# A first operand stack made by TensorE with selection matrices instead of a DMA trip through DRAM

**Trace summary.** How to read it: one execution, slowest core, us unless ns; L and a number is a source line. 1 busy time by engine, 2 the same in 40 slices (tenths; PEclk the granted TensorE clock), 3 DMA queues, 4 the chain that set the end, 5 groups by cost and what they waited for, 6 DMA issues and landing times.

```text
span 503.6 us, 8334 instructions; the slowest of 8 cores (497.0 to 503.6 us)
## 1 busy us (share of the span) xinstructions
PE 454.6 (90%) x2962; PEld 358.0 (71%) x2962; DVE 352.1 (70%) x820; ACT 303.5 (60%) x621; POOL 115.3 (23%) x105
## 2 busy tenths in 40 slices
PE   7758999898999989999998799999899999999990
PEld 6635566465889866889877456566588877889880
DVE  1659778577467665677875988887746773668876
ACT  4238989786366234646754798998745433645642
POOL 1000301001482172110317320000139542001101
PEclk9879999899999999999998999999999999999995
DMA  7889888968800100004179656940420000000002
GB/s 204 270 249 235 230 217 229 265 169 246 261 0 2 62 2 0 1 2 151 39 211 232 142 175 159 225 154 1 138 94 1 1 0 1 1 0 2 0 1 83
DMA packets 31352, 56.12 MB, mean 111 GB/s; under 512 B 2176, under 2 KB 12416, under 8 KB 31232
## 3 DMA queue, kind: packets, MB, share of 16 engines
q1 hardware_dynamic: 31312, 55.60, 40.6%
HBM read 44.06 MB, written 15.73 MB: 119 GB/s over the span
## 4 chain that ended last, share of the span: by engine, by line
PE 67%; DVE 14%; issue 5%; ACT 5%; DMA 5%; POOL 4%; SPq 1%; POOLq 0%; DVEq 0%; ACTq 0%
PE bank L780 12%; PE bank L918 10%; PE bank L757 8%; PE bank L907 7%; PE bank L950 7%; PE bank L736 5%; PE bank L721 3%; PE bank L680 3%; PE bank L739 2%; PE bank L838 2%; PE bank L852 2%; DVE masked L1516 2%; DMA stk<-qk_parts 2%; DMA pT<-in_x_turned 2%; DVE stats L1328 2%
## 5 line engine op out<-in xcount | busy, mean ns | idle before, releaser
L1516 DVE CUSTOM_DVE_ANT_0 masked<-bank,mask 128x512 f32<-128x512 f32 x128 | 85.6, 686 | 35.9 <-PE bank L907 34.4
L1170 ACT ACTIVATE probs<-masked,nmax 128x512 f32<-128x512 f32 x128 | 91.6, 717 | 31.3 <-DVE nmax L1516 31.1
L918 PE MATMUL bank<-ident,probs 128*128 128x128 f32 x512 | 79.2, 278 | 6.7 <-ACT probs L1170 2.7
L918 PEld LDWEIGHTS bank<-ident,probs 128*128 128x128 f32 x512 | 61.0, 142 | 26.7 <-issue 14.7
L907 PE MATMUL bank<-stk 128*128 128x512 f32 x128 | 62.7, 494 | 11.9 <-DMA stk<-qk_parts 5.7
L1405 DVE TENSOR_TENSOR hid_lo<-hid_z_cat,hid_hi 128x512 fp32r<-128x512 f32 x48 | 38.7, 808 | 41.4 <-ACT hid_z_cat L1080 31.1
L1162 ACT ACTIVATE pT<-bank 128x512 f32<-128x512 f32 x80 | 46.7, 584 | 8.7 <-PE bank L918 7.4
L907 PEld LDWEIGHTS bank<-stk 128*128 128x128 f32 x128 | 24.9, 196 | 34.8 <-issue 21.2
L950 PE MATMUL bank<-pT,vn 128*32 128x256 f32 x512 | 40.5, 394 | 2.7 <-DVE ag L1556 2.7
L1072 ACT ACTIVATE hid_hi<-hid_z_cat,vectors 128x512 fp32r<-128x512 f32 x32 | 23.1, 723 | 32.4 <-PE bank L780 31.7
L757 PE MATMUL bank<-stk,v_hi 128*128 128x512 f32 x128 | 41.4, 404 | 0.0
(11 more groups left out here) (167 smaller groups left out, 1058.9 us busy)
## 6 DMA issues: line engine op xcount, KB each, us to landing
stk<-qk_parts SPq DMA_DIRECT2D x64, 256.0 KB, 6.5
qk_parts<-pT SPq DMA_DIRECT2D x8, 512.0 KB, 7.8
qk_parts<-adjT_raw SPq DMA_DIRECT2D x8, 512.0 KB, 5.4
adjT_raw<-in_adj_turned SPq DMA_DIRECT2D x4, 1024.0 KB, 10.9
v_lo<-whole_V SPq DMA_DIRECT2D x4, 1024.0 KB, 12.2
probs<-in_adj SPq DMA_DIRECT2D x2, 1024.0 KB, 12.5
pT<-in_adj SPq DMA_DIRECT2D x2, 1024.0 KB, 13.1
res<-in_x SPq DMA_DIRECT2D x4, 512.0 KB, 9.8
```

Source lines behind the costliest of these rows:

```text
L918: last = pe.transpose(bank[:, k * P:(k + 1) * P], PR[:, t % PROBS, k * P:(k + 1) * P], ident[:, :])
L1170: act.activation(PR[:, i % PROBS, :], SM[:, i % MASKED, :], ACT.Exp, scale=-1.0, bias=NMAX[:, i % MASKED:i % MASKED + 1], accum_out=RS[:, ...
L1516: dve.tensor_tensor_reduce(SM[:, i % MASKED, :], banks[4 + i % SCORE_BANKS][:, :], MASK[s][:, b, :], -float(HD) ** -0.5, 3.0e38, ALU.add, ...
```

**Old kernel.**

| | before |
|---|---|
| time, median of 3 | 505.44 us |
| time of the profiled execution | 505.52 us |
| its span on the slowest core (core 3) | 503.6 us |
| spans of the 8 cores | 497.0 to 503.6 us |
| PE, DVE, ACT busy | 454.6, 352.1, 303.5 us |
| HBM read, written | 44.06, 15.73 MB |
| share of the chain that ended last: PE, DVE, ACT, DMA | 67%, 14%, 5%, 5% |

**Task.**

```python
q = split_heads(x @ Wq + bq)          # x: (32, 512, 256), 8 heads of 32
k = split_heads(x @ Wk + bk)
v = split_heads(x @ Wv + bv)
scores = jnp.einsum('bhqd,bhkd->bhqk', q, k) / np.float32(np.sqrt(HD))
scores = jnp.where(adj[:, None, :, :] > 0, scores, jnp.float32(NEG))
attn = jax.nn.softmax(scores, axis=-1)
out = jnp.einsum('bhqk,bhkd->bhqd', attn, v)
x = _layernorm(x + (out.transpose(0, 2, 1, 3).reshape(b, n, D_OUT) @ Wo + bo))
# ... three more layers on the same graphs
```

**Modification.** For the first pair's slot 0, heads 0 to 3, the two parts of q and k are no longer spilled and stacked by DMA. VectorE makes four 128x128 selection matrices out of the identity, in the buffer of slot 1's turned adjacency (9 instructions on VectorE). TensorE multiplies them with the parts (two matmuls of 32 rows for each head, 8 for q and 8 for k, with 512 columns), ScalarE copies the four q results from PSUM into `stk`, and VectorE the four k results. The k matmuls reuse the PSUM banks of q, so each waits for ScalarE's copy. The parts of this one stack lie in slot 0's turned adjacency buffer. Slot 1's values of the first pair are projected at tiles 0 and 1 of the stream, and the bias is added to slot 0's values inside the stream too. The broadcast of rows is split: the bias of v (a quarter of the bytes) is loaded ahead, the rest later; the second graph's adjacency is issued before slot 1's spill without any wait.

```diff
+        FIRST = [ADJT[0][:, 2 * w:2 * w + 2, :] for w in range(2)]
+        SEL = [[ADJT[1][:, 0, (2 * w + a) * P:(2 * w + a + 1) * P] for a in range(2)] for w in range(2)]
...
# SyncE
-                sp.dma_start(all_rows[:, :], rows_to_all(rows)).then_inc(rows_loaded, 16)
-                spill(0, 0, 0)
-                stack(0, 0, 0)
+                sp.dma_start(bv_rows, rows_to_all(rows[0:D])).then_inc(bv_loaded, 16)
                 sp.dma_start(ADJ[1], adj_v[1]).then_inc(*adj_loaded[1].step("adj"))
                 spill(0, 1, 0)
                 stack(0, 1, 0)
+                sp.dma_start(all_rows[:, D:N_ROWS], rows_to_all(rows[D:N_ROWS])).then_inc(rows_loaded, 16)
...
# TensorE
                 first_qk(0, 0)
+                pe.wait_ge(sel_made, 17)
+                for w in range(2):
+
+                    pe.wait_ge(*dve_lo.at(0, (0, 0, w)))
+                    for j in range(GH):
+                        if w:
+                            pe.wait_ge(act_sel, j + 1)
+                        rows = slice(j * HD, (j + 1) * HD)
+                        for a in range(2):
+                            last = pe.matmul(ACC[j][:, :], SEL[w][a][rows, :], FIRST[w][rows, a, :], start=a == 0, stop=a == 1)
+                        last.then_inc(pe_sel, 1)
                 first_qk(0, 1)
-                for s in SLOTS:
-                    for half in range(2):
-                        project_v(0, s, s, half)
+                for half in range(2):
+                    project_v(0, 0, 0, half)
...
-                            if i % SEG_TILES == 0:
+                            if it == 1 and i == 0:
+
+                                pe.wait_ge(dve_sel, GH)
+                            elif i % SEG_TILES == 0:
...
-                        if i < 2 and it > 1:
+                        if i < 2:
                             project_v(it, it, 1, i)
...
# ScalarE
                 split_qkv(2)
+                for j in range(GH):
+                    act.wait_ge(pe_sel, j + 1)
+                    act.activation(STK[0][:, 0, j, :], ACC[j][:, :], ACT.Copy).then_inc(act_sel, 1)
                 for w in range(2):
                     hi_part(0, 1, 0, w)
...
# VectorE
                 dve.wait_ge(consts_made, CONSTS)
+                dve.tensor_scalar(ADJT[1][:, 0, :].rearrange("p (v m) -> p v m", m=P),
+                                  ident[:, :].unsqueeze(1).to_broadcast([P, 4, P]), 0.0, None, ALU.mult).then_inc(sel_made, 1)
+                dve.wait_ge(sel_made, 1)
+                for w in range(2):
+                    for a in range(2):
+                        for j in range(GH):
+                            rows = slice(j * HD, (j + 1) * HD)
+                            copies = SEL[w][a][rows, :].rearrange("p (k b q) -> p k b q", k=2, b=2)
+                            dve.tensor_copy(copies[:, a, :, :] if w else copies[:, :, a, :],
+                                            ident[rows, rows].unsqueeze(1).to_broadcast([HD, 2, HD])).then_inc(sel_made, 1)
                 keep_xT(0, 0)
...
                 keep_xT(0, 1)
+                for j in range(GH):
+                    dve.wait_ge(pe_sel, GH + j + 1)
+                    dve.tensor_copy(STK[0][:, 1, j, :], ACC[j][:, :]).then_inc(dve_sel, 1)
                 split_qkv(2)
+                degree_in(0, 0)
                 for w in range(2):
                     lo_part(0, 1, 0, w)
-                degree_in(0, 0)
                 make_mask(0, 0)
-                dve.wait_ge(rows_loaded, 16)
-                for s in SLOTS:
-                    for half in range(2):
-                        values(s, s, half)
+                dve.wait_ge(bv_loaded, 16)
...
-                        if 0 <= i - 1 < 2 and it > 1:
+                        if it == 1 and i < 2:
+                            values(0, 0, i)
+                        if 0 <= i - 1 < 2:
                             values(it, 1, i - 1)
```

More of the change, by code:

```diff
@@ L260, in build, with parts_of @@
         PA = [AG[s][:, :, :].rearrange("p c (b d) -> p (c b) d", d=D) for s in SLOTS]
+        def parts_of(it, s, g, w):
+            return FIRST[w] if (it, s, g) == (0, 0, 0) else STG[g][w]
         TMP = [PT[:, 1, s, :, :] for s in SLOTS]
@@ L281, in build @@
         columns_loaded, rows_loaded = once("columns_loaded"), once("rows_loaded")
+        bv_loaded = once("bv_loaded")
         wo_loaded = once("wo_loaded")
@@ L295, in build @@
         w1_lo, cat_lo = (once(f"{n}_lo_made") for n in ("w1", "w_cat"))
+        sel_made = once("selection_made")
+        pe_sel = once("first_stack_in_psum")
+        act_sel, dve_sel = once("first_q_stacked"), once("first_k_stacked")
         diag_made = once("diagonals_made")
@@ L338, in build @@
         gram_kept = signal("gram_kept", range(7))
-        spilled = [signal(f"spilled{w}", [(s, 1) for s in SLOTS], 16, ahead=[(s, 0) for s in SLOTS]) for w in range(2)]
-        stacked = [[signal(f"stacked{s}{w}", [(1, r) for r in range(4)], 16, ahead=[(0, r) for r in range(4)])
+        spilled = [signal(f"spilled{w}", [(0, 1), (1, 1), (0, 0)], 16, ahead=[(1, 0)]) for w in range(2)]
+        rows_1, rows_0 = ([(g, r) for r in range(4)] for g in (1, 0))
+        stacked = [[signal(f"stacked{s}{w}", rows_1 if s else rows_1 + rows_0, 16, ahead=rows_0 if s else ())
                     for w in range(2)] for s in SLOTS]
@@ L463, in build @@
         work += work_xnT(0) + work_p1(0) + work_qk(0) + work_xnT(1) + work_p1(1)
-        work += work_qk(1) + [(("v at start", s, h), dve_v, (s, h), -s) for s in SLOTS for h in range(2)]
+        work += work_qk(1) + [(("v at start", 0, h), dve_v, (0, h)) for h in range(2)]
         while len(work) % 4:
@@ L477, in v_key @@
         def v_key(turn, s, half):
-            return ("v in stream" if s and turn > 1 else "v at start", s, half)
+            return ("v in stream" if s else "v at start", s, half)
         def ran(it, key):
[L483 to L486, removed]
             if key[0] in ("v1T", "v1_gram"):
@@ L498, in bank_read @@
                 elif work[n][0] is not None and ran(it - back, work[n][0]):
-                    return work[n][1].at(it, work[n][2], back + sum(work[n][3:]))
+                    return work[n][1].at(it, work[n][2], back)
                 else:
@@ L533, in spill @@
                     for w in range(2):
-                        if not (g == 0 and it == 0):
+                        if not (g == 0 and it == 0 or (it, s, g) == (1, 0, 1)):
                             sp.wait_ge(*stacked[s][w].at(it, (1 - g, 3), g))
@@ L1012, in hi_part @@
                 def hi_part(it, s, g, w):
-                    if s:
+                    if s and it:
                         act.wait_ge(*spilled[w].at(it, (0, g)))
                     act.wait_ge(*pe_qk.at(it, (s, g, w)))
-                    act.activation(STG[g][w][:, 0, :], work_bank(("qk", s, g, w))[:, :], ACT.Identity,
+                    act.activation(parts_of(it, s, g, w)[:, 0, :], work_bank(("qk", s, g, w))[:, :], ACT.Identity,
                                    bias=bqk[:, w, g:g + 1]).then_inc(*act_hi.step((s, g, w)))
@@ L1259, in lo_part @@
                     dve.wait_ge(*act_hi.at(it, (s, g, w)))
-                    dve.scalar_tensor_tensor(out=STG[g][w][:, 1, :], in0=work_bank(("qk", s, g, w))[:, :],
-                                             scalar=bqk[:, w, g:g + 1], in1=STG[g][w][:, 0, :],
+                    dve.scalar_tensor_tensor(out=parts_of(it, s, g, w)[:, 1, :], in0=work_bank(("qk", s, g, w))[:, :],
+                                             scalar=bqk[:, w, g:g + 1], in1=parts_of(it, s, g, w)[:, 0, :],
                                              op0=ALU.add, op1=ALU.subtract).then_inc(*dve_lo.step((s, g, w)))
```

**Estimate beforehand.** Ahead of the first score matmul the kernel was taken as bound by a trip through DRAM; 6.5 us sooner, less 2.8 for value work and 0.5 for a spill wait, gives 3.2 us: 502.2 us, range 499.5 to 504.6.

**After the run.** Faster: a run takes 1.1% less time than it did.

| | before | after |
|---|---|---|
| time, median | 505.04 us (4 runs) | 498.6 us (4 runs, 498.05 to 499.89) |
| ratio to before, 95% interval | | 0.9891 [0.9867, 0.9915] |
| the same kernel on a second chip: ratio | 502.3 us | 499.3 us, 0.9943 [0.9922, 0.9965] |
| time of the profiled execution | 505.52 us | 498.45 us |
| its span on the slowest core | 503.6 us (core 3) | 496.6 us (core 0) |

In some executions the cores of one die show a lower granted clock and take longer; medians and ratios leave those out. The kernel became faster on both chips, by 1.1% on the first and by 0.6% on the second.

A forecast was written before the change was run, and what follows sets the result against it.

The forecast's parts named there:

- The start: Ahead of the first score matmul: without the trip through DRAM it starts near 25 us, 6.5 us sooner.
- The parts: Steps ahead of the first score matmul: q stacked near 17 us and k near 18.5 us.
- TensorE's own order: Before the stream: stacking first moves slot 1's projections from 20.1 to some 22 us; 24 value matmuls follow, about 2.8 us.
- The pay-back: In the stream's first tiles: slot 1's value matmuls and four additions, formerly in idle time, cost 2.8 us for both.
- The wait for slot 1's spill: Before the copies of tiles 2 and 3: a likely wait of about half a microsecond.
- Nearly all of it reaches the end, since TensorE leads the chain: From the first score matmul on: nearly all of the 3.2 us sum reaches the end, as TensorE leads the chain.
- The feared way to a slower kernel: Slot 1's spill and stack late behind adjacency loads, second segment still over 7 us, about 507 us; slower by over 0.3%: 0.05.

**Why the prediction was right in direction and short in size.**

**The main cause.** The first score tile no longer waits for a trip through DRAM. In the kernel before, 14.5 us of the chain of waits lay in that trip: high and low parts of q and k were written to DRAM and read back in stack order. TensorE's selection matmuls, with copies by ScalarE and VectorE, now do the same by 19.3 us, and the stream starts 6.9 us sooner (first masked tile at 25.6 us instead of 32.5 us, medians of the 8 cores). Holding the start back by about 6 us with idle work on TensorE, with the traffic still removed, undid the gain: 505.3 us against 501.9 us of the kernel before in the same rounds, of which 2.0 us are an overlap of GpSimd and VectorE that the later start brought about. The earlier start reaches the end only because the same change took 3 MB out of busy DMA queues and issued the load of the second graph's adjacency sooner (in the kernel before the DMA engines are 60% busy or more in each of the first eleven slices of the page; the ninth has a 6). With the 3 MB put back, and the adjacency load behind them, the first tile still came at 25.4 us, but the kernel took 505.2 us against 499.3 us: the later stacks were issued as late as before, after waiting for their spills to land, and the stream stood still for them. With that load late and no traffic added, tile 48, the first of the fourth segment, was masked at 89.7 us, against 86.9 us in the changed kernel and 93.0 us with the traffic. Neither half gives the gain by itself.

**The start, forecast 6.5 us sooner, with the first score matmul near 25 us: right.** Measured 25.0 us, 6.6 us sooner (medians of the 8 cores), and 6.9 us for the first masked tile, as the first score matmuls are also faster. The parts held nearly: q stacked near 17 us (17.1), k near 18.5 us (19.3). The prediction also had TensorE's own order, and no longer the stack, set the start, as the trace shows. The eight 32-row selection matmuls for q were cheap: with 512 columns each they took 0.74 us from first start to last end, where 128-row matmuls with 512 columns start 0.23 us apart at a granted clock of 1.00 and eight would take 2 us. The eight for k took 2.59 us on that core and 2.1 us on others whose clock stayed at 1.00, as each pair waits for ScalarE's copy of q to leave its bank. The Trainium skill, in "TensorE: Matmul & The Clock Gate", section "Part 3: Packing small matmuls — row/col tiling", describes that matmuls in different 32-row strips of the array run at the same time; the trace agrees for this case.

**The pay-back, forecast 2.8 us for the value work moved into the stream: a term that was too large.** Measured 1.7 us: the first eight tiles took 10.95 us instead of 9.25 us. Two effects lie in this number. With the values back ahead of the stream the eight tiles took 8.5 us, so the value work costs 2.4 us there, near the forecast. But the old 9.25 us were 0.7 us longer than these 8.5 us, and beside that stands a low TensorE clock after 4.7 to 8.9 us of idle time: the granted clock over the first tiles was 0.67 to 0.80 on the cores before, a mixture of the 1.2 and 2.4 GHz levels, and 1.00 on every core of the kernel with the values ahead. A first score matmul took 0.78 us before and 0.40 us after. The prediction did not price this, though the 0.78 us and a granted clock of 0.84 over the first 14.6 us of the stream stood in its rows.

**The wait for slot 1's spill, forecast 0.5 us: did not come.** Tile 8 followed tile 0 in 10.95 us on nearly every core, with no DMA wait in the chain. Slot 1's spill had landed by 25.0 us, when its stack was issued (median of the cores; 35.4 us before), ahead of the first copy that waits for it. With the 3 MB put back the eight tiles took 11.7 us.

**"Nearly all of it reaches the end, since TensorE leads the chain": true, but the reason given does not carry it, and so far it was luck.** The prediction put the removed traffic at nothing. In the kernel before, the fourth segment's stack was issued near 79 us and its first tile masked at 93.1 us; with the traffic put back, at the same issue time of near 79 us, the early stream had to wait and masked that tile at 93.0 us. So DMA was a second limit right behind the first. The feared way to a slower kernel, that slot 1's spill and stack come late behind the adjacency loads and hold the second segment for over 7 us, is of the same kind. Once the 3 MB were put back it came about in another place: the second segment began 1.1 us late, the third 3.4 us and the fourth 6.0 us.

**The move of the value work into the stream, part of the change: worth nothing that can be measured.** Without it the kernel took 499.4 us, with it 499.3 us; added alone to the kernel before it cost 0.27%.

**The number.** The forecast sum was 6.5 - 2.8 - 0.5 = 3.2 us; by the measured terms it is 6.9 - 1.7 - 0 = 5.2 us, and the time fell by 5.5 us by the ratio (6.4 us between the medians). Forecast 502.2 us, from 505.44 us; measured 498.6 us on the first chip, 0.9 us below the stated range, and a ratio of 0.9891, which is 499.9 us on 505.44 us and inside it. On the second chip the ratio was 0.9943. The cores' mean span there fell from 498.1 to 492.5 us, 5.5 us, close to the 5.2 to 6.2 us by which the tiles came sooner in the traces of the first chip, but the slowest core of each run only by 3.0 us (500.3 to 497.4), because the cores spread more widely: 8.7 us between fastest and slowest instead of 4.3. Part of that spread is made at the start. Busy time by stretch of the changed kernel on the second chip (stretch; length; busy us and instructions of PE, PEld, DVE, ACT, POOL; granted clock; DMA share; GB/s), the core with the earliest first tile (22.2 us) and then the one with the latest (27.6 us):

```profile
14.00:24.00 10.00, 10.00 (x65) 8.63 (x64) 9.85 (x14) 3.12 (x6) 0.00 (x0) 1.00 0.45 166
```

```profile
14.00:24.00 10.00, 9.09 (x29) 6.63 (x30) 7.83 (x11) 3.11 (x6) 0.00 (x0) 0.51 0.28 104
```

In the same 10 us one core got through 65 matmuls at a granted clock of 1.00 and the other through 29 at 0.51. TensorE had stood idle for 0.4 us ahead of the first selection matmul on the one and for 2.4 us on the other. The core that began first was also the first to end (span 487.9 us), and the one that began last the last (496.6 us). In the kernel before, the clock differed among the cores as well (0.55 to 1.00 from 14 to 20 us), but the DRAM trip hid this: all cores began within 1.8 us of each other.

**What to carry to other kernels.**

A wait at the head of a stream is worth what it holds back, less what was done in its shadow, plus the clock that the idle time cost. Before counting an earlier start as a gain, look up when the next transfers of the same queue are issued and when they are needed: here they moved forward only because the change also took bytes out of the queue ahead of them and issued a load earlier. And where the time is that of the slowest core, a wait common to all cores that turns into work at a varying clock can give the mean more than the maximum, as on the second chip here (5.5 us against 3.0 us).

**What the runs showed of the hardware.**

- GpSimd's tensor addition (128x1024, two SBUF inputs) and VectorE's operations from SBUF to SBUF hold each other up. On core 3 of the kernel with the start held back, the mask took 1.96 us instead of 1.22 us, the copy of 128x256 took 1.64 us instead of 0.29 us, and GpSimd's pair of additions 5.71 us instead of 4.72 us. It cost 2.0 us of a stream in which VectorE is the busiest engine. The Trainium skill, in "SBUF — State Buffer", section "Who interferes with whom", states that copies and tensor_scalar operations in a two-port mode and GpSimd share a port pair that one holds for a whole instruction. The trace agrees: the copy ended at 49.14 us, 0.15 us after GpSimd's second addition at 48.99 us, and on the four other cores where the two met it ended 0.15 or 0.16 us after it as well; that addition, started while the mask was still running, took 3.37 us where the first took 2.39 us.
- On the second chip, 2.4 us of idle TensorE time ahead of the selection were followed by a granted clock of 0.51 from 14 to 24 us, in which TensorE was busy for 9.1 us. Over the 8 cores the clock in this stretch was 1.00 after 0.4 and 0.6 us of idle time, 0.66 or 0.83 after 1.2 to 1.7 us, and 0.51 after 2.4 us.
